# Value bias moved to the residual, VO rounded straight from PSUM, and another order at the start and in the first FFN tiles

### What is the reference?

```
x: (1, 2048, 256)   ctx: (1, 1601, 256)   all float32
xn = layernorm(x)
q = xn @ Wq.T + bq;  k = ctx @ Wk.T + bk;  v = ctx @ Wv.T + bv
attended = softmax(q @ k.T / 16) @ v
x = x + tanh(g_xattn) * ((xn + attended) @ Wo.T + bo)
z = layernorm(x)                                   # FFN: 8 experts, rank 64, the top 2 of them
logits = z @ Wg.T + bg;  gates = softmax(top2(logits))
h = gelu(z @ W1[e].T);   x = x + tanh(g_ffn) * sum_top2 gate * 2 * (h @ W2[e].T)
```

### What was edited?

The value bias is no longer added to each VO tile. Its row is scaled by tanh(g_xattn) when it is copied, and GpSimd adds it to both tiles of a pair of X, once they are normalized and before the residual. VO_hi is a ScalarE copy straight from the PSUM bank, VO_lo is what VectorE subtracts from the same bank, and the bank is free when VO_lo is done; the buffer VO_sum and GpSimd's part in VO go away. ScalarE and VectorE get another order in pairs 0 and 1 and in FFN tiles 1 to 3.

```diff
 # GpSimd
-            def vo_low(n):
-                pool.wait_ge(s_vo_hi, n + 1)
-                pool.tensor_tensor(VO_lo[0:k, n, 0:D], VO_sum[0:k, n % 3, :], f32(VO_hi[0:k, n, 0:D]),
-                                   ALU.subtract).then_inc(s_vo_lo, 1)
+            def add_value_bias(g):
+                pool.wait_ge(s_vb, 1)
+                pool.wait_ge(s_xn, 2 * g + 2)
+                two = X[:, 2 * g * D:(2 * g + 2) * D].rearrange("p (h d) -> p h d", h=2)
+                pool.tensor_tensor(two, two, vo_bias[:].unsqueeze(1).to_broadcast([P, 2, D]), ALU.add
+                                   ).then_inc(s_xvb, 1)
             x_moments(0)
             x_moments(1)
-            for n in range(KT):
-                vo_low(n)
+            add_value_bias(0)
+            add_value_bias(1)
...
             for g in range(GROUPS):
+                if 1 <= g < GROUPS - 1:
+                    add_value_bias(g + 1)
                 for i in range(NP):
                     pT_low(g, i)
                     if i == 3 and g + 2 < GROUPS:
 # TensorE
-                last_read[3] and [4]: (s_vo_sum, KT - 2), (s_vo_sum, KT - 1)
+                last_read[3] and [4]: (s_vo_lo, KT - 2), (s_vo_lo, KT - 1)
                 if n >= 4:
-                    pe.wait_ge(s_vo_sum, n - 3)
+                    pe.wait_ge(s_vo_lo, n - 3)
 # ScalarE
-            act.activation(vo_bias[:], A[0][:, 0:D], ACT.Copy).then_inc(s_vb, 1)
             act.activation(gate_tanh[:], gates[:], ACT.Tanh).then_inc(s_gate, 1)
+            act.activation(vo_bias[:], A[0][:, 0:D], ACT.Copy, scale=gate_tanh[:, 0:1]).then_inc(s_vb, 1)
...
             def VO_high(n):
-                act.wait_ge(s_vo_sum, n + 1)
-                act.activation(VO_hi[0:k, n, 0:D], VO_sum[0:k, n % 3, :], ACT.Copy).then_inc(s_vo_hi, 1)
+                act.wait_ge(s_vo_mm, n + 1)
+                act.activation(VO_hi[0:k, n, 0:D], VO_bank(n)[0:k, :], ACT.Copy).then_inc(s_vo_hi, 1)
 # order of ScalarE, before (V: VO_high, E: exponentials(0, i), H: pT_high(0, i), K: keep_scores(1, i))
-  V0-3 E0 V4 E1 V5 H0 V6 E2 V7 H1 V8 E3 xnT_high(1) H2 V9-12 K0 K1 E4 K2 H3 K3 E5 K4 H4 K5 E6 H5 K6 H6 normalize_x(2)
+  V0-4 E0 V5 E1 V6 H0 V7 V8 E2 V9 xnT_high(1) V10 H1 V11 V12 K0 E3 K1 H2 K2 H3 K3 normalize_x(2) K4 E4 K5 H4 K6 E5 H5 E6 H6
 # VectorE
-            def VO_add(n):
-                dve.wait_ge(s_vo_mm, n + 1)
-                dve.tensor_tensor(VO_sum[0:k, n % 3, :], VO_bank(n)[0:k, :], vo_bias[0:k, :], ALU.add
-                                  ).then_inc(s_vo_sum, 1)
+            def VO_low(n):
+                dve.wait_ge(s_vo_hi, n + 1)
+                dve.tensor_tensor(VO_lo[0:k, n, 0:D], VO_bank(n)[0:k, :], f32(VO_hi[0:k, n, 0:D]), ALU.subtract
+                                  ).then_inc(s_vo_lo, 1)
 # order of VectorE (A: VO_add, W: VO_low, L: less_max(0, i))
-  A0 A1 query_max(0) A2-4 L0 A5 L1 A6 L2 A7 L3 A8 L4 A9 xnT_low(1) L5 A10 L6 A11 A12 x_statistics(2)
+  W0 W1 query_max(0) W2-4 L0 W5 L1 W6 W7 L2 W8 W9 xnT_low(1) W10 L3 W11 W12 L4 x_statistics(2) L5 L6
 # FFN, ScalarE
             zT_high(4)
+            hT_high(1)
             gelu(3)
             gate_of_two(3)
             normalize_z(5)
-            hT_high(1)
             hT_high(2)
 # FFN, VectorE
             route(3)
             hT_low(1)
+            finish(0)
             spread_gates(3)
-            finish(0)
             hT_low(2)
```

More of the change, by code:

```diff
@@ L93, in flamingo_layer @@
         KQ_lo = sb("KQ_lo", [P, DC, KPAD], F32R)
-        VO_sum = sb("VO_sum", [P, 3, D])
         VO_hi = sb("VO_hi", [P, KT, DV], F32R)
@@ L198, in flamingo_layer @@
         s_vb_mm = sem("vo_bias_product"); s_vb = sem("vo_bias_ready")
-        s_vo_mm = sem("VO_product"); s_vo_sum = sem("VO_sum_ready"); s_vo_hi = sem("VO_hi_ready")
+        s_xvb = sem("x_plus_value_bias"); s_vo_mm = sem("VO_product"); s_vo_hi = sem("VO_hi_ready")
         s_vo_lo = sem("VO_lo_ready")
@@ L276, in flamingo_layer @@
                 last_read[slot(g, NP)] = (s_w_lo, g)
-        last_read[3] = (s_vo_sum, KT - 2)
-        last_read[4] = (s_vo_sum, KT - 1)
+        last_read[3] = (s_vo_lo, KT - 2)
+        last_read[4] = (s_vo_lo, KT - 1)
         def ctx_bank(g):
@@ L397, in x_moments @@
                 pool.tensor_tensor(x_shift[:], x_negm[:], x_rstd[:], ALU.mult).then_inc(s_xsh, 1)
-            def vo_low(n):
-                k = key_rows(n)
-                pool.wait_ge(s_vo_hi, n + 1)
-                pool.tensor_tensor(VO_lo[0:k, n, 0:D], VO_sum[0:k, n % 3, :], f32(VO_hi[0:k, n, 0:D]),
-                                   ALU.subtract).then_inc(s_vo_lo, 1)
+            def add_value_bias(g):
[4 more added lines that the diff above has]
+                                   ).then_inc(s_xvb, 1)
             def pT_low(g, i):
@@ L629, in weigh @@
                     if g == 0:
-                        pe.wait_ge(s_vo_sum, KT)
                         pe.wait_ge(s_vo_lo, KT)
@@ L875, in _ @@
             act.activation(flat(wvo_hi[:]), A[1][:], ACT.Copy).then_inc(s_wvo_hi, 1)
-            act.wait_ge(s_vb_mm, 1)
-            act.activation(vo_bias[:], A[0][:, 0:D], ACT.Copy).then_inc(s_vb, 1)
             act.wait_ge(ld["gates"], 32)
             act.activation(gate_tanh[:], gates[:], ACT.Tanh).then_inc(s_gate, 1)
+            act.wait_ge(s_vb_mm, 1)
+            act.wait_ge(s_gate, 1)
+            act.activation(vo_bias[:], A[0][:, 0:D], ACT.Copy, scale=gate_tanh[:, 0:1]).then_inc(s_vb, 1)
             def keep_scores(g, i):
@@ L918, in _ @@
                 keep_scores(0, i)
-            for n in range(4):
+            for n in range(5):
                 VO_high(n)
             exponentials(0, 0)
-            VO_high(4)
+            VO_high(5)
             exponentials(0, 1)
-            VO_high(5)
+            VO_high(6)
             pT_high(0, 0)
-            VO_high(6)
+            VO_high(7)
+            VO_high(8)
             exponentials(0, 2)
-            VO_high(7)
+            VO_high(9)
+            xnT_high(1)
+            VO_high(10)
             pT_high(0, 1)
-            VO_high(8)
+            VO_high(11)
+            VO_high(12)
+            keep_scores(1, 0)
             exponentials(0, 3)
-            xnT_high(1)
+            keep_scores(1, 1)
             pT_high(0, 2)
[L934 to L939, removed]
             keep_scores(1, 2)
@@ L942, in _ @@
             keep_scores(1, 3)
+            normalize_x(2)
+            keep_scores(1, 4)
+            exponentials(0, 4)
+            keep_scores(1, 5)
+            pT_high(0, 4)
+            keep_scores(1, 6)
             exponentials(0, 5)
-            keep_scores(1, 4)
-            pT_high(0, 4)
-            keep_scores(1, 5)
+            pT_high(0, 5)
             exponentials(0, 6)
-            pT_high(0, 5)
-            keep_scores(1, 6)
             pT_high(0, 6)
-            normalize_x(2)
             def normalize_z(t):
@@ L1194, in residual @@
                 dve.wait_ge(s_gate, 1)
+                dve.wait_ge(s_xvb, g + 1)
                 dve.wait_ge(s_proj, g + 1)
@@ L1227, in weights_low @@
                                   ALU.subtract).then_inc(s_w_lo, 1)
-            def VO_add(n):
+            def VO_low(n):
                 k = key_rows(n)
-                dve.wait_ge(s_vo_mm, n + 1)
-                if n >= 3:
-                    dve.wait_ge(s_vo_lo, n - 2)
-                dve.tensor_tensor(VO_sum[0:k, n % 3, :], VO_bank(n)[0:k, :], vo_bias[0:k, :], ALU.add
-                                  ).then_inc(s_vo_sum, 1)
+                dve.wait_ge(s_vo_hi, n + 1)
+                dve.tensor_tensor(VO_lo[0:k, n, 0:D], VO_bank(n)[0:k, :], f32(VO_hi[0:k, n, 0:D]), ALU.subtract
+                                  ).then_inc(s_vo_lo, 1)
             dve.wait_ge(s_gate, 1)
@@ L1244, in _ @@
             residual(0)
-            dve.wait_ge(s_vb, 1)
-            VO_add(0)
-            VO_add(1)
+            VO_low(0)
+            VO_low(1)
             query_max(0)
[L1249 to L1254, removed]
-            xnT_low(1)
+            VO_low(2)
+            VO_low(3)
+            VO_low(4)
+            less_max(0, 0)
+            VO_low(5)
+            less_max(0, 1)
+            VO_low(6)
+            VO_low(7)
+            less_max(0, 2)
+            VO_low(8)
+            VO_low(9)
+            xnT_low(1)
+            VO_low(10)
+            less_max(0, 3)
+            VO_low(11)
+            VO_low(12)
+            less_max(0, 4)
+            x_statistics(2)
             less_max(0, 5)
-            VO_add(10)
             less_max(0, 6)
-            VO_add(11)
-            VO_add(12)
-            x_statistics(2)
             def zT_low(t):
```

### What does the profiler show before the change?

One profiled execution on the slowest core, in us unless ns is written; L12 is line 12 of the kernel. 1 busy time (PEld: TensorE's weight loads), 2 busy tenths in 40 slices (PEclk: granted clock), 3 DMA queues, 4 the chain that ended last, 5 costly groups with the idle time before them and its releaser, 6 DMA issues.

```text
span 277.4 us, 5826 instructions
## 1 busy us (share of the span) xinstructions
PE 263.9 (95%) x2112; PEld 259.4 (94%) x2112; DVE 183.8 (66%) x525; ACT 164.6 (59%) x380; POOL 112.4 (41%) x151
## 2 busy tenths in 40 slices
PE   6999997979999999999999999999999879999995
PEld 5898997979999999999999999999999779999994
DVE  0798478596657657657657657665683637777784
ACT  2565648882874883783782783774863405555540
POOL 1022035991660660670580580492573312222221
PEclk9999999997999999999999999999999959999999
DMA  6932300000000000000000000000000000111112
GB/s 200 340 155 84 71 1 0 2 1 0 2 0 4 0 2 0 4 0 2 0 2 0 4 0 1 2 0 2 0 2 0 4 35 3 41 38 41 38 38 78
DMA packets 7227, 8.31 MB, mean 30 GB/s; under 512 B 3670, under 2 KB 5536, under 8 KB 6944
## 3 DMA queue, kind: packets, MB, share of 16 engines
q1 hardware_dynamic: 6656, 7.95, 8.4%
q10 hardware_dynamic: 544, 0.00, 0.1%
HBM read 5.85 MB, written 2.10 MB: 29 GB/s over the span
## 4 chain that ended last, share of the span: by engine, by line
PE 86%; DVE 6%; ACT 3%; DMA 2%; issue 1%; SPq 1%; DVEq 0%
PE S L464 12%; PE S L466 12%; PE S L465 12%; PE A L464 12%; PE A L466 12%; PE A L465 12%; DMA ctx_nat<-in_ctx 2%; DVE max_two L1168 2%; PE T L465 1%; PE T L464 1%; PE T L466 1%; PE T L696 1%; PE B L727 1%; DVE max_two L1161 1%; PE B L613 1%
## 5 line engine op out<-in xcount | busy, mean ns | idle before, releaser
L464 PE MATMUL A<-VO_hi,pT_hi 128*128 128x258 f32 (+1 forms) x208 | 61.8, 297 | 0.0
L464 PE MATMUL S<-xnT_hi,KQ_hi 128*128 128x256 f32 (+1 forms) x208 | 58.6, 282 | 1.7 <-DVE VO_sum L1235 1.7
L466 PE MATMUL A<-VO_hi,pT_lo 128*128 128x258 f32 (+1 forms) x208 | 59.3, 285 | 0.0
L465 PE MATMUL A<-VO_lo,pT_hi 128*128 128x258 f32 (+1 forms) x208 | 59.2, 284 | 0.0
L465 PE MATMUL S<-xnT_lo,KQ_hi 128*128 128x256 f32 (+1 forms) x208 | 58.4, 281 | 0.0
L466 PE MATMUL S<-xnT_hi,KQ_lo 128*128 128x256 f32 (+1 forms) x208 | 58.4, 281 | 0.0
L409 POOL TENSOR_TENSOR pT_lo<-sT_odd,pT_hi 128x512 fp32r<-128x512 f32 (+1 forms) x28 | 33.6, 1215 | 39.6 <-ACT pT_hi L904 39.6
L409 POOL TENSOR_TENSOR pT_lo<-ctx_nat,pT_hi 128x512 fp32r<-128x512 f32 (+1 forms) x28 | 34.2, 1243 | 33.6 <-ACT pT_hi L904 33.6
L464 PEld LDWEIGHTS S<-xnT_hi,KQ_hi 128*128 128x128 f32 (+1 forms) x208 | 38.2, 184 | 2.5 <-issue 2.3
L465 PEld LDWEIGHTS A<-VO_lo,pT_hi 128*128 128x128 f32 (+1 forms) x208 | 40.0, 193 | 0.0
L464 PEld LDWEIGHTS A<-VO_hi,pT_hi 128*128 128x128 f32 (+1 forms) x208 | 39.9, 192 | 0.0
(11 more groups left out here) (208 smaller groups left out, 671.1 us busy)
## 6 DMA issues: line engine op xcount, KB each, us to landing
X<-in_x SPq DMA_DIRECT2D x2, 1024.0 KB, 9.0
out<-X SPq DMA_DIRECT2D x7, 256.0 KB, 2.0
ctx_nat<-in_ctx SPq DMA_DIRECT2D x2, 512.0 KB, 5.7
ctx_nat<-in_ctx SPq DMA_DIRECT2D x2, 256.0 KB, 3.7
w_kv<-in_L_ffn_W SPq DMA_DIRECT2D x1, 512.0 KB, 3.8
w_out<-in_L_ffn_W SPq DMA_DIRECT2D x2, 256.0 KB, 4.1
w_kv<-in_L_xattn_Wk SPq DMA_DIRECT2D x1, 256.0 KB, 4.6
wq<-in_L_xattn_Wq SPq DMA_DIRECT2D x1, 256.0 KB, 4.9
```

The lines of the kernel that those rows point to most:

```text
L464: pe.matmul(dst, lhs_hi, rhs_hi, start=first, stop=False)
L465: pe.matmul(dst, lhs_hi, rhs_lo, start=False, stop=False)
L466: return pe.matmul(dst, lhs_lo, rhs_hi, start=False, stop=last)
```

### What were the times without the change?

| | |
|---|---|
| time, median of 3 runs | 279.5 us (278.34 to 280.16) |
| the profiled execution | 279.62 us, span 277.4 us |
| busy: TensorE, VectorE, ScalarE, GpSimd | 95%, 66%, 59%, 41% |
| chain that ended last | TensorE 86%, VectorE 6%, ScalarE 3% |

### What was predicted before the run?

TensorE was taken to set the time, through three idle places and the slow clock after two of them. Gains of 0.5 (VO), 1.9 (pair 1) and 4.8 us (FFN) sum to 7.2; 279.5 - 7.2 gives 272.3 us, range 270 to 276.5.

### Did it help?

The edit hardly moved the run time (+0.42%).

The changed kernel takes 280.26 us in the median against 278.56 us of the kernel before in the same series: ratio 1.0042, 95% interval 1.0023 to 1.0061. The forecast was 272.3 us and a gain. The profiled execution has a span of 277.9 us (before 277.4 us) and a time of 279.64 us. (One run of each kernel was disturbed, 427 and 1,439 us; the ratio leaves them out.)

A forecast was written before the change was run, and what follows sets the result against it.

The forecast's parts named there:

- 0.5 us for VO: VO products: VectorE keeps as many operations, and a bank comes free only after ScalarE and VectorE in turn; 0.5 us gained.
- 1.9 us for pair 1: Maximum of pair 1: a TensorE wait of 1 to 2 us remains, without the loss of clock; 1.9 us gained.
- nothing for the additions to X: GpSimd's value bias additions to X: they fall into slack, so no term in the sum.
- 4.8 us for the FFN: Second down product of the FFN: wait shrinks by 1.9 us to about 1.3, some 2.9 us of slow clock go.
- TensorE's idle places and the clock around them: TensorE idles 1.7, 2.4 and 3.2 us at three places; the last two also lose about 1.7 and 3.4 us to clock.
- case of 281 us: ScalarE's wait for GpSimd and the longer bank ring each hold TensorE 3 us more, clock drops, FFN gain is eaten.
- For pair 1 the rival: Maximum of pair 1: GpSimd's lo parts hold VectorE's maxima; 2 us or more of wait stay, 278 to 280 us.
- For the later pairs the rival: Pairs 2 to 6: lag comes from more work or another chain; waits and 280.3 us stay wherever the addition stands.

### Why was the prediction wrong?

**The main cause.** The change gained in the FFN about what it lost in the attention part, 4.6 against 4.8 us, and both losses come from the place of one instruction in an engine's order. ScalarE's normalization of pair 2, put ahead of the last three score pieces of pair 1, cost 5.0 us: with it put back alone the changed kernel went from 280.26 to 275.27 us. GpSimd's bias addition, put where VectorE runs maxima with two operands in SBUF, cost 3.3 us: moved behind the third lo part, the kernel took 276.93 us. With both moved it took 271.83 us. The two costs are together more than the 4.8 us lost, because the rest of the new order gains at pair 1 what these two took away again: with the normalization put back, the kernel is 2.91 us ahead of the kernel before at pair 2, not 1.98 us behind.

In terms of the forecast's sum, 0.5 us for VO became a loss of 0.14, 1.9 us for pair 1 a loss of 1.84, nothing for the additions to X a loss of 2.86, and 4.8 us for the FFN a gain of 4.56: 7.2 us expected, and 0.28 us lost.

That the corrected kernel lands within half a microsecond of the 272.3 us forecast is in part luck. In its profiled execution pair 1 gains not 1.9 but about 3.9 us (from its first score to pair 7 it takes 140.33 us, the kernel before 144.19 us), VO gains nothing, and the execution left the load at the start some 1.25 us later than that of the kernel before (first maximum at 31.73 against 30.48 us), which was not traced further.

**That TensorE's idle places and the clock around them bound the kernel: right.** In the kernel before, the waits of 2.4 and 3.2 us are followed by half clock, and one of 1.7 us is not. In the changed kernel half clock sets in during a wait of 3.2 us and lasts to 69.2 us, and waits of up to 1.5 us are not followed by it.

**That the FFN order gains 4.8 us: right in its mechanism, and near in size.** The forecast took away 1.24 us of idle time and 0.7 us of gate work, left a wait of 1.3 us, and counted 2.9 us of slow clock. The wait became 1.5 us, the clock of 220 to 240 us went from 0.83 to 1.00, and the changed kernel made up 4.56 us between the last pair and the third down product (4.84 us behind, then 0.28). With this order alone the kernel before fell from 278.90 to 275.41 us, 3.5 us by the medians, somewhat less than forecast.

**That VO straight from PSUM gains 0.5 us: it gained nothing.** The scores of pair 1 start 0.14 us later than before. VectorE's additions became subtractions of the same size, and TensorE waits for the eleventh lo part where it waited for the eleventh sum. A bank needs two engines in turn now: there is a wait of 0.2 us inside the VO products, the last of them starts 0.53 us later, and the wait behind it is shorter by 0.39 us.

**That pair 1 gains 1.9 us: this step failed.** The forecast saw that ScalarE would wait for GpSimd's moments, and estimated 1 to 2 us of TensorE's wait left with the clock kept. ScalarE waited 3.17 us, TensorE 3.2 us, and the clock fell to half: around pair 1 the kernel lost 1.84 us. Two things were sized too low. GpSimd's third and fourth lo parts and its power operation were themselves held by VectorE's maxima: the moments took 2.2 us from 55.63 us on, where in pair 3 they take 1.7 us, and the two lo parts 3.0 us where two take 2.5 us. That is 1.0 us; without it, ScalarE would still have waited some 2.1 us, an estimate from these durations, so the place in the order is the larger part. And the estimate lay near the waits that cost clock, so that a microsecond more of waiting brought also the slow clock; in the kernel before, 2.4 us of wait had already done so. An estimate with the clock's step within its error should be two cases, each with its chance, and not one mean: the forecast gave the clock no chance of its own. It named this loss only in its case of 281 us, as ScalarE's wait for GpSimd together with a longer wait for VO's banks; the first of the two came, with 0.8 us more wait for TensorE and not 3, and the second did not.

**That GpSimd's additions to X fall into slack: this step failed too, and it cannot be seen in GpSimd's share.** The forecast put the additions at nothing. GpSimd had been busy for 41% of the span and its queue had room, but the addition lands on VectorE's second maximum of pairs 2 to 6, which takes 1.40 us in place of 0.42 us. In the kernel before, the maximum of pair 3 was ready at 106.79 us and TensorE came for it at 107.12 us: 0.33 us of slack, against 0.98 us added. The 0.65 us left over are about the 0.54 to 0.63 us for which TensorE then waited in each of pairs 3 to 6; the lag grows by 0.54 to 0.79 us a pair, and the 0.2 us above the wait were not traced further. In pair 2 the slow clock of pair 1 had left slack enough, and pair 7 has no addition beside its maximum.

The Trainium skill, "SBUF — State Buffer", section "Who interferes with whom", says that VectorE and GpSimd share a pair of SBUF ports, that a VectorE instruction with two inputs in SBUF contends with a GpSimd instruction that reads SBUF, that the one that comes second is blocked until the first is done, and that a VectorE instruction with at most one SBUF input is not touched, outside certain fast modes. Where they can be compared the traces agree: the maximum with both inputs in SBUF ends 0.28 us behind the addition and takes 1.40 us, and the subtraction with one input in PSUM keeps its 0.6 us with the same addition beside it. That ports are the reason no run here shows. With the place of the addition in time, that rule of the Trainium skill would have named the collision before the run.

**The rivals.** For pair 1 the rival was that GpSimd's lo parts hold the maxima, as they did in the kernel before (its first maximum of pair 1 took 2.76 us). That effect is real, but with the normalization put back TensorE shows no wait for this maximum although one of its operations still takes 1.40 us, so it does not carry the loss. For the later pairs the rival was the extra work or the longer chain from the addition to the residual; the same work and chain at another place took 106.43 us from pair 2 to pair 7, like the 106.42 us of the kernel before.

### What carries over to other kernels?

An engine with half of its time free still has bad places: before work is moved to GpSimd, look at what VectorE runs at that moment and where its operands lie, and compare the stretch with the slack of what TensorE takes next, not with the shares of busy time. In an order list, put an instruction that waits for a long chain on another engine behind the work that TensorE needs soon, even if it is itself urgent for a later stage. And a changed order is best judged by one mark per stage in both traces: the lags showed one loss of 1.8 us, one of 0.5 to 0.8 us a pair, and a gain of 4.6 us, which the end time had added up to nearly nothing.

### What was not expected of the hardware?

GpSimd and VectorE hold each other in turn. In pair 3 of the changed kernel the addition started at 104.06 us, while VectorE's first maximum ran until 104.65 us, and took 1.75 us in place of 1.30; then the second maximum, which starts at 104.69 us, ended 0.28 us behind the addition, at 1.40 us in place of 0.42. Moved to a place where VectorE has one operand in PSUM, the same addition took 1.30 us and stretched nothing.

The granted clock fell in a wait of 2.4 us: in the kernel before TensorE stopped at about 60.7 us, and the mean clock of the window from 62 to 63 us is 0.76, with 0.50 in the next one; waits of 1.2 to 1.7 us left it at 1.00 in all six kernels. What such a wait costs does not follow from its length alone. In the changed kernel the clock fell at 62.4 us, 1.7 us after TensorE had stopped, and came back at 69.2 us; with only the bias addition moved, the wait was again 3.2 us, but the clock fell 2.9 us after the stop, at 64.5 us, and was back at 67.9 us.
